# Dividing the seventh tile of the weighted sums at column 64 instead of 125

### Which function is being tuned?

```python
x = x + tanh(g_xattn) * xattn(layernorm(x), ctx, mask)
x = x + tanh(g_ffn) * moe(layernorm(x))

# xattn, for every batch element:
scores = einsum('bhtd,bhsd->bhts', q, k) / sqrt(128)
attn = softmax(where(mask, scores, -inf))
out = einsum('bhts,bhsd->bhtd', attn, v).reshape(B, T, H * 128) @ Wo
```

### What was edited?

The constant CUT says how many of the seventh tile's 129 columns lie at the end of the first PSUM bank; the rest lie at the end of the second. It was 512 - 3 * 129 = 125, all that is left of the first bank, and becomes 64. With it the two pieces of `weighted`, and the two copies that finish the seventh tile in `normalise` (ScalarE the first piece, VectorE the second), have 64 and 65 columns (64 in a product or copy without the sum of weights). The number of instructions stays the same.

```diff
 VC = DV + 1
-CUT = 512 - 3 * VC
+CUT = 64
...
                 for t in range(3):
                     nc.scalar.activation(o_f[:, t, :], o_ps[:, 0, t * VC:t * VC + DV], ACT.Copy,
                                              scale=rden[:, t:t + 1])
-                s = nc.scalar.activation(o_f[:, 6, 0:CUT], o_ps[:, 0, 3 * VC:], ACT.Copy, scale=rden[:, 6:7])
+                s = nc.scalar.activation(o_f[:, 6, 0:CUT], o_ps[:, 0, 3 * VC:3 * VC + CUT], ACT.Copy, scale=rden[:, 6:7])
```

### Where does the old version spend its time?

One profiled execution on the slowest core, in us unless ns is written; L12 is line 12 of the kernel. 1 busy time (PEld: TensorE's weight loads), 2 busy tenths in 40 slices (PEclk: granted clock), 3 DMA queues, 4 the chain that ended last, 5 costly groups with the idle time before them and its releaser, 6 DMA issues.

```text
span 1640.2 us, 35700 instructions
## 1 busy us (share of the span) xinstructions
PE 1541.1 (94%) x14916; PEld 1147.6 (70%) x14916; DVE 1210.7 (74%) x2664; ACT 991.5 (60%) x1409; POOL 974.6 (59%) x490
## 2 busy tenths in 40 slices
PE   6799999989999999998899999998989999999878
PEld 4377777764667777785567777777556777778645
DVE  5788888845788888863688888884478888887255
ACT  5677777763157777774317777776414777777321
POOL 0588888850048888882007888885102888889300
PEclk9799999999999999999999999999999999999979
DMA  9112222211012221221002122221100122221000
GB/s 322 54 55 67 62 67 68 65 24 43 1 42 59 71 59 55 66 55 54 1 1 66 55 66 65 66 68 33 43 1 23 55 74 64 70 55 21 4 1 12
DMA packets 85185, 87.44 MB, mean 53 GB/s; under 512 B 58656, under 2 KB 76288, under 8 KB 85024
## 3 DMA queue, kind: packets, MB, share of 16 engines
q1 hardware_dynamic: 79456, 79.65, 17.0%
q10 hardware_dynamic: 5568, 5.51, 1.2%
HBM read 70.46 MB, written 1.84 MB: 44 GB/s over the span
## 4 chain that ended last, share of the span: by engine, by line
PE 82%; DVE 11%; ACT 4%; issue 3%; DMA 0%; POOL 0%; POOLq 0%; DVEq 0%; SPq 0%
PE o_ps L1054 26%; PE sc_ps L1032 24%; PE sc_ps L955 15%; PE a_ps L1006 7%; PE a_ps L955 5%; DVE sc_ps L788 2%; ACT p_f L528 2%; DVE xn L731 2%; DVE o_f L770 1%; PE o_ps L1006 1%; PE a_ps L1010 1%; DVE q_all L720 1%; PE sc_ps L970 1%; PE o_ps L1178 1%; DMA q_all<-in_wqT 0%
## 5 line engine op out<-in xcount | busy, mean ns | idle before, releaser
L426 POOL TENSOR_TENSOR p_hl<-p_f,p_hl 125x896 f16<-125x896 f32 x384 | 720.5, 1891 | 467.5 <-ACT p_f L528 464.2
L1054 PEld LDWEIGHTS o_ps<-keys,p_hl 125*128 125x128 f16 x9216 | 547.0, 97 | 88.5 <-POOL p_hl L426 21.1
L1054 PE MATMUL o_ps<-keys,p_hl 125*128 125x129 f16 (+4 forms) x9216 | 577.3, 213 | 11.6 <-ACT o_f L540 7.6
L1032 PE MATMUL sc_ps<-q_all,keys 128*125 128x448 f16 x2304 | 543.9, 357 | 13.9 <-ACT p_f L528 13.9
L788 DVE SCALAR_TENSOR_TENSOR sc_ps<-sc_ps,mask_c,shift_b 125x896 f32<-125x896 f32 x384 | 444.3, 1157 | 96.3 <-PE sc_ps L1032 84.4
L523 ACT ACTIVATE p_hl<-sc_ps 125x896 f16<-125x896 f32 x384 | 352.2, 917 | 258.0 <-DVE sc_ps L788 258.0
L731 DVE CUSTOM_DVE_ANT_0 xn<-a_ps,mask_b 128x500 f32<-128x500 f32 x609 | 395.5, 674 | 73.3 <-PE a_ps L1006 50.1
L1032 PEld LDWEIGHTS sc_ps<-q_all,keys 128*125 128x125 f16 x2304 | 296.5, 137 | 123.9 <-ACT p_f L528 25.5
L528 ACT ACTIVATE p_f<-sc_ps 125x896 f32<-125x896 f32 x384 | 350.9, 914 | 0.0
L1006 PE MATMUL a_ps<-keys,q_all 128*128 128x500 f16 x609 | 231.3, 381 | 6.9 <-DVE maxes L731 2.5
L632 ACT ACTIVATE p_f<-sc_ps 128x448 f32<-128x448 f32 x56 | 30.4, 543 | 211.6 <-PE sc_ps L955 211.6
(11 more groups left out here) (141 smaller groups left out, 1285.0 us busy)
## 6 DMA issues: line engine op xcount, KB each, us to landing
ct_f<-in_ctxT SPq DMA_DIRECT2D x32, 750.0 KB, 4.2
c_f<-in_ctx SPq DMA_DIRECT2D x32, 750.0 KB
mask_u<-in_maskT SPq DMA_DIRECT2D x32, 187.5 KB
q_all<-in_wqT SPq DMA_DIRECT2D x2, 1024.0 KB, 9.4
keys<-in_wo SPq DMA_DIRECT2D x2, 1024.0 KB, 10.7
p_f<-in_x ACTq DMA_DIRECT2D x4, 448.0 KB, 3.7
xg<-in_x ACTq DMA_DIRECT2D x4, 448.0 KB, 3.9
out<-xg ACTq DMA_DIRECT2D x4, 448.0 KB, 3.2
```

The source lines that it names most:

```text
L426: nc.gpsimd.tensor_tensor(p_hl[0:SP, k % NPB, 1, :], p_f[0:SP, k % 2, :], p_hl[0:SP, k % NPB, 0, :], ALU.subtract).then_inc(p_ready, 1)
L1032: mm = nc.tensor.matmul(sc_ps[k % 2][0:SP, a, 0:HALF], ct[u][kp][:, keys_k], q_all[:, b % GB, qp, a * HALF:(a + 1) * HALF], start=n_pass = ...
L1054: mm = nc.tensor.matmul(o_ps[:, bank, at:at + c1 - c0], p[:, q], cv[u][0:SP, k, c + c0:c + c1], start=k == 0 and t in (0, 3) and n == 0, s ...
```

### How fast was the old version?

| what | value |
|---|---|
| device time, median of three | 1643.05 us |
| profiled execution, device time and span | 1641.89 us, 1640.2 us |
| TensorE matmul busy | 1541.1 us, 94% |
| TensorE weight load busy (overlaps the matmuls) | 1147.6 us, 70% |
| VectorE, ScalarE, GpSimd busy | 1210.7, 991.5, 974.6 us |
| weighted sums (line 1054): matmuls, weight loads | 9216 of each |
| share of the weighted sums in the chain that ended last | 26% |
| granted TensorE clock, mean of the span | 0.977 of full speed |

### What was predicted before the run?

TensorE was taken to bound the batches, busy 267.22 of 275.00 us. Shorter pairs were to save 23 to 28 us, 21 us net after returning waits, giving 1622 us, range 1614 to 1637.

### Did it help?

The edit saved 1.3% of the run time.

The changed kernel takes 1621.4 us (median, 1620.37 to 1622.41) against 1642.72 us for the kernel before: a ratio of 0.9868, with a 95% interval of 0.9854 to 0.9883, or 21.3 us. The forecast was 1622 us.

The account below looks back on a forecast made before the run.

Parts of the forecast that it names:

- net saving: Over the run: 23 to 28 us saved in the weighted sums, less some returning as waits, taken as 21 us net.
- TensorE sets the pace: In a group's eight batches: TensorE busy 267.22 of 275.00 us, its waits only 6.0 us, so shorter weighted sums shorten the batch.
- The floor: In the seventh tile's pieces: 26 ns as the least cost of one matmul with its own weight load, not of 4 columns.
- Each new piece: In the weighted sums: 64 or 65 columns cost about 29 ns by columns alone, about 31 with 4 ns fixed per matmul.
- gross saving: In the weighted sums: pairs take 58 to 62 ns instead of 82, saving 23 to 28 us over 384 steps.
- Waits: In the batches: some saving returns as waits, since GpSimd is 84% busy and the step feeding the weighted sums passes through it.
- The copies that finish the seventh tile: In the normalisation: ScalarE's last copy shrinks to 64 columns, VectorE's grows to 64; well under 0.1 us per batch, either way.
- The feared slower case: In the weighted sums: 64 columns don't hide the next weight load; 45 ns a piece, about 1652 us; chance of slower 0.05.

### Why was the prediction right?

The main cause of the gain is that a matmul with its own weight load occupied TensorE for about 0.03 us, whether it streamed 3, 4, 33 or 56 columns. Each of the seventh tile's three products is made by two matmuls, 384 times over in the run. Before, the 3 or 4 columns cut off had a matmul of their own and cost 0.03 us beside the 0.05 us of the other 125; divided at 64, both pieces cost 0.03 us. So each of the 384 steps of the weighted sums fell by 0.06 us, which took 23.4 us of busy time off TensorE in the four stretches of sums (one for each group of eight batch elements, from the first matmul of its sums to the last), where it was busy 98% of the time. Those stretches shrank by 19.8 us, of 21.3 us measured in all (1642.72 to 1621.4 us).

- The forecast of 1622 us was 0.6 us off, and in part that is luck. The net saving was put at 21 us, and the sums gave 19.8; the rest came from parts that the change doesn't touch, and those took 7.0 us more than before in the kernel divided at 96, which changes nothing in them either.
- That TensorE sets the pace in the stretches of sums held: it was busy for 266.52 of 272.54 us there, and 85% of the busy time that was removed from it (19.8 of 23.4 us) came off the stretches.
- The floor was read as 26 ns, by taking 56 ns for 125 columns off a pair's 82. By the starts in the trace 125 columns cost 54 ns and 3 or 4 columns 28 to 30. The pair was nearly right, its division 2 to 4 ns off. That it is a floor and not a price of columns was shown by a kernel whose small piece was widened from 4 to 56 columns in two of three products: 1644.2 us against 1643.35, a ratio of 1.0005 (0.9996 to 1.0015), where paid columns would have cost 17 us.
- The Trainium skill's page "TensorE: Matmul & The Clock Gate", section "Back-to-back issue gap", gives matmuls of 1 to 64 columns one gap of about 60 cycles, some 25 ns. The trace agrees in kind, with 27 to 30 ns for 3, 4, 33 and 56 columns at a granted clock of 1.00.
- Each new piece was put at 29 to 31 ns, 29 by columns alone. The six of a step took 0.19 us, about 32 ns each. So of the gross saving of 23 to 28 us only the lower end came true: its upper end, with 29 ns a piece, was too large by about 4 us.
- Waits were to take a few microseconds back, by way of GpSimd; 3.6 us came back in the stretches of sums, but hardly by that way. The wait of the scores for ScalarE's second exponential rose from 13.9 to 18.4 us over the run. The profile puts 10.9 us instead of 4.0 down to GpSimd, but 6.4 of them still end 0.15 us behind ScalarE's last copy, as before; GpSimd's own waits grew by 0.5 us. So the size of this step was right and its place wrong.
- The copies that finish the seventh tile were said to move well under 0.1 us per batch element, either way. With their new sizes alone, the sums still at 125 and 4 columns (a kernel that leaves columns 64 to 124 of the seventh tile out of the output), a stretch of eight batch elements became 0.38 us longer, 0.05 us each, and the kernel took 1644.5 us, ratio 1.001 (1.0001 to 1.0019). The wait for the second exponential rose to 17.0 us there, behind a copy on VectorE of 276 ns instead of 213. The more even copies are no part of the gain; that they make up 1.5 of the 3.6 us that came back is likely but not shown.
- The feared slower case, that 64 columns don't hide the next 128-column weight load and a piece takes 45 ns, didn't come: 32 ns hold a piece and its load. For longer matmuls the same section of the Trainium skill gives about 81 ns for each one of 128 columns in a stream of loads and matmuls. Here twelve such pairs take 0.69 us, 57.5 ns each, and the measurement decides.

Divided at 96, the kernel took 1635.62 us. TensorE's busy time in the sums fell by 13.6 us, as a 29 ns floor and a 42 ns piece give it, and the sums became 11.5 us shorter, but the untouched stretches between and behind them took 7.0 us longer, most of them at a lower granted clock (0.94 where it had been 0.97, for instance). So at 125, 96 and 64 columns the gain follows the size of the long piece.

Divided at 4, with the short piece first, the kernel took 1640.26 us. TensorE's busy time fell by 7.8 us over the run although the pieces have the same sizes as before, most of it in the matmuls of the scores behind a step that now ends on a long piece.

It stays open whether the floor is the issue of the matmul or the weight load that goes with it. No kernel here changed one without the other.

### What carries over to other kernels?

Where a tile must be divided because it doesn't fit, divide it evenly rather than into a long piece and a sliver; a sliver of 4 columns cost more than half of what 125 did (29 of 54 ns), and as much as 56 columns. Read the cost of a matmul from the distance between starts, not from its duration: the 4-column matmuls were shown as 169 ns long and the 125-column ones as 216. And before counting on such a gain, see that TensorE is busy nearly all of that stretch; here it was, 266.52 of 272.54 us, and 85% of what the matmuls saved came off the time. And where the profile names one engine for a wait that has several, compare the ends of all of them with the start: a constant distance, here 0.15 us behind ScalarE's copy, tells which one ended it.

### What was not expected?

The stretches between the groups' sums, in which no kernel here changed an instruction, took 118.96 to 122.81 us, the longer ones at lower granted clocks: 118.96 us at 0.99, 120.28 at 0.97, 122.74 at 0.94 in one run of the kernel before. The stretches of sums, always at 1.00, repeated to 0.05 us within a run. A change of a few microseconds in the sums is therefore seen better in their own stretches than in the total time: the division at 96 gained 11.5 us there and 7.7 in the total.
